# One second-layer bias for all experts, applied in the shared network: a 16-row fp32 product in place of a bias product in every expert block

## The chip, the cores and the metric

The kernel runs on one core of one Trainium2 chip. The metric is the device time of one execution in microseconds (us). Three runs of the kernel before took 1665.55 to 1667.02 us, with a median of 1666.43 us. All matrix products run on TensorE (PE in the profile; its weight loads are PEld). VectorE is DVE, ScalarE is ACT, GpSimd is POOL, and SP only issues transfers.

## The reference, cut to what matters

The program is a sandwich: a mixture-of-experts layer, an attention-like layer, and the same mixture-of-experts layer again. Each expert layer adds half of this to its input (4096 tokens of 256 features, 15 experts, 3 of them used per token):

```python
logits = xt @ gate_w.T
scores = jax.nn.softmax(logits, axis=-1)
topk_w, topk_idx = jax.lax.top_k(scores, TOPK)
topk_w = topk_w / (jnp.sum(topk_w, axis=-1, keepdims=True) + 1e-20)
comb = jnp.zeros((T, E), xt.dtype).at[jnp.arange(T)[:, None], topk_idx].add(topk_w)
...
a = jax.nn.gelu(g, approximate=False) * xh * geglu_mult[:, None, :]
yexp = jnp.einsum('etf,edf->etd', a, fc2_w) + fc2_b[:, None, :]
y = jnp.einsum('etd,te->td', yexp, comb)
...
as_ = jax.nn.gelu(gs, approximate=False) * xs * s_geglu_mult
ys = as_ @ s_fc2_w.T + s_fc2_b
return (y + ys).reshape(s, b, d)
```

The experts' second bias `fc2_b` reaches a token as the sum over its three experts of share times bias, that is `comb @ fc2_b`, a product with 15 rows. The shared network's second bias `s_fc2_b` is added to every token with share 1.

## The kernel before, in words

`phase_experts` runs twice, as m1 and as m2, with the attention phase between. It has two stages with a barrier behind each.

The first stage is `route`. Tokens come in 8 chunks of 512 (`NC` chunks of `TC` = 4 tiles of 128). In its first part each chunk is normalized, transposed and scored. Then it runs the shared network chunk by chunk (`turn`): `fc1(c, f)` for f = 0 to 3 are products of 512 columns, and `fc2` of the chunk before stands behind `fc1(c, 1)`. Both split their fp32 operands in two fp32r parts, three products for one (`products`). `fc2` fills `py` for four tiles, 12 products of 256 columns each, and starts each tile with one bf16 bias product: `ones3` (three rows of ones, the rest zero) times the last part of `bias`, which holds every bias split in three bf16 rows. ACT applies Gelu and splits (`a_high`), DVE multiplies and splits (`a_low`), ACT copies `py` out (`halve`) and stores it (`store`). At the same time POOL scatters the rows of `xg` into blocks by expert, 192 indirect transfers, with 15 more in m1. A row of `xg` holds 256 features, the token's number, and 15 halved shares. The stage ends when every engine has come to the barrier; POOL and ACT are the last.

The second stage is `experts`: 110 blocks of 128 rows. For block b PE turns the rows of block b+1 (`turn_x`), does `fc1` of b (8 fp32 products of 128 columns; an fp32 product stands in the trace as two records), and `fc2` of b-1: a bf16 bias product, then two fp32 products of 256 columns. ACT copies weights, transposed rows and shares and applies Gelu; DVE multiplies and scales by the share; POOL adds the rows into the sum in memory with one indirect transfer a block.

The bias rows are made once, in m1: DVE splits them (`split_bias`), SP sends them to memory and back. All order is written by hand with semaphores: `s_y`, `s_a`, `s_alo`, `s_acc` and so on count finished steps. `tag` m1 is `first`.

Of the kernel before, what the change touches and what calls it, by code (L numbers as in the profile page):

```python
# [13 lines left out]
P = 128  # L14
# [28 lines left out]
RW = D + 1 + E  # L43
GE = 32
W1 = KD * 2 * F + 2 * KF
NBIAS = E * D + D
B2, BS2 = 0, E * D
# [39 lines left out]
def macaron_kernel(nc, x, mu_x, W_x1, W_x2, x_biasT, W_r, W_w1, W_w2, b_w2, W_k, W_v, W_g, u, gn_w, gn_b,  # L87
# [4 lines left out]
    with ctx:  # L92
# [24 lines left out]
        bias_dram = dram("bias_scratch", (3, NBIAS), BF16)  # L117
# [10 lines left out]
        ones3 = sb("ones3", [P, P], BF16)  # L128
# [5 lines left out]
        bias = sb("bias", [P, NBIAS], BF16)  # L134
# [18 lines left out]
        def route(tag, x_src, w1, w2, sums):  # L153
            first = tag == "m1"

            def s(n):
# [3 lines left out]
            s_cst, s_ident, s_braw, s_bpart, s_bout, s_bin = (  # L160
                s(n) for n in ("cst", "ident", "braw", "bpart", "bout", "bin"))
# [9 lines left out]
            with ExitStack() as sc:  # L171
# [56 lines left out]
                psS = ps(f"{tag}_psS", [P, P], scope=sc)  # L228
# [15 lines left out]
                if first:  # L244
                    braw = w2[0:E + 1, raw:raw + D]
                    bpart = w2[0:E + 1, raw + D:raw + D + 3 * D // 2].bitcast(BF16).rearrange("e (n d) -> e n d", n=3)

# [9 lines left out]
                def _(sp):  # L257
# [8 lines left out]
                    if first:  # L266
                        sp.wait_ge(s_gate, 1)
                        sp.dma_start(gate[:, :, 0:E], gate_wT.rearrange("(k p) e -> p k e", p=P)).then_inc(s_gate, 16)
                        sp.dma_start(braw[0:E, :], fc2_b[:, :]).then_inc(s_braw, 16)
                        sp.dma_start(braw[E:E + 1, :], s_fc2_b.rearrange("(o d) -> o d", o=1)).then_inc(s_braw, 16)  # L270
# [41 lines left out]
                def _(pool):  # L312
# [9 lines left out]
                    if first:  # L322
                        pool.memset(zero[:, :], 0.0).then_inc(s_cst, 1)
                        pool.memset(bias[:, :].bitcast(U32), 0).then_inc(s_cst, 1)
                        pool.memset(ones[:, :], 1.0).then_inc(s_cst, 1)
                        pool.memset(ones3[:, :], 0.0).then_inc(s_cst, 1)
                        pool.wait_ge(s_cst, 5)
                        pool.affine_select(out=tri[:, :], in_=ones[:, :], compare_op=ALU.is_gt, fill=0.0,
                                           base=0, pattern=[[1, P]], channel_multiplier=-1).then_inc(s_cst, 1)
                        for n, r in enumerate((0, 32, 64)):  # L330
                            pool.wait_ge(s_cst, 6 + n)
                            pool.memset(ones3[r:r + 1, :], 1.0).then_inc(s_cst, 1)
# [9 lines left out]
                    if first:  # L342
                        pool.wait_ge(s_cst, 9)
                    pool.wait_ge(s_iota, 1)
                    for c in range(NC):
                        norm(c)
                        if c == 0:
                            pool.wait_ge(s_normp, 1)
                            pool.iota(xg_i[:, :, D], pattern=[[P, NT]], base=0, channel_multiplier=1).then_inc(s_iota, 1)
# [9 lines left out]
                            pool.wait_ge(s_iota, 6 if first else 5)  # L359
# [22 lines left out]
                def _(dve):  # L382
# [21 lines left out]
                    def find(c):  # L404
# [11 lines left out]
                        if c == 0:  # L416
                            dve.wait_ge(s_iota, 5)
# [5 lines left out]

                    def split_bias():
                        dve.wait_ge(s_braw, 2 * 16)
                        for n in range(3):
                            if n:
                                ch.link(dve.tensor_tensor(braw[:, :], braw[:, :], bpart[:, n - 1, :], ALU.subtract))
                            dve.tensor_copy(bpart[:, n, :], braw[:, :]).then_inc(s_bpart, 1)
                            dve.wait_ge(s_bpart, n + 1)  # L430
# [128 lines left out]
                    for c in range(NC + 3):  # L559
# [6 lines left out]
                        if c == 1 and first:  # L566
                            split_bias()
# [1283 lines left out]
```

## Time and profile before

| | |
|---|---|
| median of three runs | 1666.43 us |
| the profiled execution, its own time | 1659.68 us |
| its span, first to last instruction | 1658.0 us |
| PE busy | 1408.0 us, 85% of the span |
| DVE, ACT, POOL busy | 904.0, 823.0, 892.2 us |
| mean granted TensorE clock | 0.917 of full speed |

All times of the trace are counted from the first instruction of the profiled execution. Its stages are: route of m1 up to 222.7 us, blocks of m1 up to about 569, attention up to about 1046, route of m2 up to 1262.2, blocks of m2 up to about 1608, and a last phase of transfers and sums. A busy matrix engine is not one at its peak, since records of neighbouring products overlap; what a product costs is the distance from its start to the start of the next.

### The profile page before, as it was taken

The numbers are of one execution on the slowest core, as the hardware profiler recorded it, in microseconds if no ns is written. First come the engines' busy times: TensorE is split into PE (matmuls) and PEld (weight loads), VectorE is DVE, ScalarE is ACT, GpSimd is POOL, SyncE is SP. The second block draws the span as 40 slices with busy tenths as digits, with TensorE's granted clock in tenths as the row PEclk, the third lists the DMA queues.
The fourth block names the chain that finished last, engine by engine and source line by source line (L and its number), as shares of the span: only waits on it lengthen the run. The fifth ranks groups of instructions, "written<-read, shape, count | busy, mean of one in ns | idle before, by whom it ended". The sixth has DMA issues, their size and how long they took to land. (4 is left out here: it accounts for less than half of the span.)

```text
span 1658.0 us, 29302 instructions
## 1 busy us (share of the span) xinstructions
PE 1408.0 (85%) x8822; PEld 1116.4 (67%) x8823; DVE 904.0 (55%) x2164; ACT 823.0 (50%) x1707; POOL 892.2 (54%) x733
## 2 busy tenths in 40 slices
PE   4699979999999469999999985468997999999940
PEld 3478869999999324355544553347887999999940
DVE  6854413333333138999999996477442333333322
ACT  4333346666666235565455642343434666666620
POOL 3377725554555336678877784127761555555530
PEclk9899989999999768899899997589998999999975
DMA  8355635555555421011022000406663555555547
GB/s 290 116 204 181 233 83 93 91 91 90 90 91 92 85 82 51 13 64 45 19 64 64 26 26 26 153 32 225 220 211 74 92 91 91 91 91 91 92 85 252
DMA packets 152571, 174.29 MB, mean 105 GB/s; under 512 B 19811, under 2 KB 137603, under 8 KB 152419
## 3 DMA queue, kind: packets, MB, share of 16 engines
q1 hardware_dynamic: 98198, 102.96, 20.4%
q0 software_dynamic: 41616, 57.69, 20.3%
q10 hardware_dynamic: 12672, 12.58, 2.2%
q8 instruction: 43, 0.70, 0.2%
q14 instruction: 42, 0.34, 0.1%
HBM read 92.58 MB, written 84.80 MB: 107 GB/s over the span
## 5 line engine op out<-in xcount | busy, mean ns | idle before, releaser
L927 PE MATMUL m_eph<-m_exT,m_ew1s 128*128 128x128 f32 x3520 | 431.7, 276 | 0.0
L927 PEld LDWEIGHTS m_eph<-m_exT,m_ew1s 128*128 128x128 f32 x3520 | 413.2, 193 | 0.4 <-issue 0.2
L829 POOL DMA_INDIRECT sum_scratch<-m_ey,m_esidx x165 | 256.5, 1555 | 289.5 <-DVE m_esidx L880 282.5
L889 DVE SCALAR_TENSOR_TENSOR m_eaT<-m_eph,m_ew1s,m_ege 128x128 f32<-128x128 f32 x440 | 134.1, 347 | 410.0 <-ACT m_ege L855 410.0
L855 ACT ACTIVATE m_ege<-m_eph,m_ew1s 128x128 f32<-128x128 f32 x440 | 137.5, 363 | 218.0 <-PE m_eph L927 217.1
L840 ACT ACTIVATE m_ew1s<-m_w 128x1028 f32 x220 | 233.0, 1059 | 25.3 <-issue 13.4
L362 POOL DMA_INDIRECT xg_scratch<-m_xg,m_pos x192 | 198.2, 1032 | 78.3 <-issue 58.2
L938 PE MATMUL m_epy<-m_w,m_eaT 128*128 x880 | 226.6, 380 | 0.0
L722 PE MATMUL m_ph<-m_xTs,m_ws1s 128*128 128x512 f32 x768 | 185.4, 400 | 11.2 <-DVE m_aT L547 11.2
L1173 POOL TENSOR_TENSOR t_P<-t_S,t_rT 128x512 f32<-128x512 f32 x128 | 163.2, 1282 | 55.9 <-DVE t_S L1277 42.0
L722 PEld LDWEIGHTS m_ph<-m_xTs,m_ws1s 128*128 128x128 f32 x768 | 146.2, 193 | 45.3 <-DVE m_aT L547 8.4
L1277 DVE TENSOR_TENSOR_SCAN t_S<-t_dec,t_S,t_psV 128x512 f32<-128x512 f32 x128 | 163.9, 1280 | 6.7
L938 PEld LDWEIGHTS m_epy<-m_w,m_eaT 128*128 128x128 f32 x880 | 150.0, 190 | 13.9
L829 POOL DMA_INDIRECT x_scratch<-m_ey,m_esidx x55 | 85.7, 1558 | 76.5 <-DVE m_esidx L880 76.2
L1150 POOL TENSOR_TENSOR t_xi<-t_tm,t_yT 128x512 f32<-128x512 f32 x80 | 88.9, 1118 | 67.8 <-DVE t_tm L1259 61.4
L1664 PEld LDWEIGHTS t_psV<-ident,t_rep 128*128 128x128 f32 x512 | 60.7, 149 | 91.6 <-issue 72.5
L898 DVE TENSOR_SCALAR m_ey<-m_epy,m_eshare 128x256 f32<-128x256 f32 x220 | 104.6, 475 | 2.3 <-PE m_epy L938 2.3
L722 PE MATMUL m_py<-m_ws2s,m_aTs 128*128 128x256 f32 x768 | 104.8, 295 | 0.0
L1664 PE MATMUL t_psV<-ident,t_rep 128*128 128x128 f32 x512 | 87.0, 297 | 20.4 <-DVE t_S L1277 18.9
L917 PE MATMUL m_epT<-ident,m_exg 128*128 128x128 f32 x440 | 85.2, 276 | 18.9 <-DMA m_exg<-xg_scratch 18.9
L722 PEld LDWEIGHTS m_py<-m_ws2s,m_aTs 128*128 128x128 f32 x768 | 99.4, 196 | 0.0
L917 PEld LDWEIGHTS m_epT<-ident,m_exg 128*128 128x128 f32 x440 | 62.0, 142 | 41.6 <-DMA m_exg<-xg_scratch 20.1
(193 smaller groups left out, 1926.2 us busy)
## 6 DMA issues: line engine op xcount, KB each, us to landing
m_exg<-xg_scratch SPq DMA_DIRECT2D x220, 136.0 KB, 2.2
m_w<-in_fc_wT SPq DMA_DIRECT2D x30, 512.0 KB, 5.1
sum_scratch<-m_xr ACTq DMA_DIRECT2D x16, 512.0 KB, 5.1
t_part<-sum_scratch SPq DMA_DIRECT2D x16, 512.0 KB, 5.7
m_w<-in_fc_wT SPq DMA_DIRECT2D x30, 256.0 KB, 6.5
m_xg<-in_x SPq DMA_DIRECT2D x8, 512.0 KB, 7.1
x_scratch<-t_x SPq DMA_DIRECT2D x8, 512.0 KB, 2.9
t_xr<-x_scratch SPq DMA_DIRECT2D x8, 512.0 KB, 3.9
```

What stands on the lines that cost most here:

```text
L362: pool.indirect_dma_start(out=xg_dram[:, :], out_offset=bass.IndirectOffsetOnAxis(ap=idx, axis=0), in_=rows, in_offset=None).then_inc(s_sc ...
L722: last = pe.matmul(dst, left(i, n), right(j, n), start=start and t == 0, stop=t == len(terms) - 1)
L829: pool.indirect_dma_start(out=sums[b % 2][:, :], out_offset=bass.IndirectOffsetOnAxis(ap=sidx[b % R][:, 0:1], axis=0), in_=y[b % R][:, :], ...
L840: act.activation(w1s[q % R][:, :], w1[:, bass.ds(e * W1, W1)], ACT.Copy).then_inc(s_w1, 1)
L855: last = act.activation(ge[q % 2][:, f, :], ph[q % 2][:, KF + f, :], ACT.Gelu, bias=w1s[q % R][:, b1 + KF + f:b1 + KF + f + 1])
L889: last = dve.scalar_tensor_tensor(aT[q % 2][:, f, :], ph[q % 2][:, f, :], w1s[q % R][:, b1 + f:b1 + f + 1], ge[q % 2][:, f, :], ALU.add, A ...
L917: last = pe.transpose(pT[q % 2][:, k, :], xg[q % R][:, k * P:(k + 1) * P], ident[:, :])
L927: last = pe.matmul(ph[q % 2][:, f, :], w1s[q % R][:, k * 2 * F + f * P:k * 2 * F + (f + 1) * P], xT[q % 2][:, k, :], start=k == 0, stop=k ...
L938: last = pe.matmul(py[q % 2][:, :], aT[q % 2][:, k, :], w2[:, bass.ds(e * (KF * D) + k * D, D)], start=False, stop=k == KF - 1)
L1173: pool.tensor_tensor(Pr[v % 8][:, :], St[:, v, 0:C], rT[n % 2][:, :], ALU.mult).then_inc(S["P"], 1)
L1277: dve.tensor_tensor_scan(St[:, v, 1:C + 1], dec[n % 2][:, :], psV[v % 2][:, :], St[:, v, 0:1], ALU.mult, ALU.add).then_inc(S["S"], 1)
L1664: last = pe.transpose(psV[v % 2][:, i * P:(i + 1) * P], rep[v % 4][:, i, :], ident[:, :])
```

## The change

The bias product leaves the blocks, 110 in each of m1 and m2. In exchange a row of `xg` gets one more column, 0.5, ahead of the halved shares. In the shared network PE transposes these 16 columns for each of a chunk's four tiles (`turn_shares`), ACT copies the four transposed pieces out of `psS`, doubled, into `shT` (`keep_shares`), and the first product of each tile in `fc2` becomes `shT` (16 rows by 128 tokens, fp32) times `b2` (16 rows: the shared bias, then the 15 experts' biases). The splitting of the biases into bf16 parts and their way through memory go. Rows of `xg` grow from 1088 to 1092 bytes.

```diff
-RW = D + 1 + E
+RW = D + 2 + E
...
-        ones3 = sb("ones3", [P, P], BF16)
...
-        bias = sb("bias", [P, NBIAS], BF16)
+        b2 = sb("b2", [E + 1, D])
...
-                psS = ps(f"{tag}_psS", [P, P], scope=sc)
+                psS = ps(f"{tag}_psS", [P, C], scope=sc)
+                shT = small("shT", [E + 1, C])
...
-                        sp.wait_ge(s_cst, 9)
+                        sp.wait_ge(s_cst, 2)
                         sp.dma_start(xg_dram[NF * P:NB * P, :].rearrange("(b p) d -> p b d", p=P),
                                      bcast(zero[:, :], 1, NB - NF)).then_inc(s_tail, 16)
-                        sp.wait_ge(s_bpart, 3)
-                        for n in range(3):
-                            sp.dma_start(bias_dram[n].rearrange("(e d) -> e d", d=D), bpart[:, n, :]).then_inc(s_bout, 16)
-                        sp.wait_ge(s_bout, 3 * 16)
-                        for n, r in enumerate((0, 32, 64)):
-                            sp.dma_start(bias[r:r + 1, :], bias_dram[n:n + 1, :]).then_inc(s_bin, 16)
                         sp.dma_start(sums[1][0:T, :].rearrange("(p i) d -> p (i d)", p=P),
                                      x_src.rearrange("(p i) d -> p (i d)", p=P)).then_inc(s_copied, 16)
...
-                        pool.memset(bias[:, :].bitcast(U32), 0).then_inc(s_cst, 1)
...
+                            pool.memset(xg[:, :, D + 1:D + 2], 0.5).then_inc(s_iota, 1)
...
-                        if c == 1 and first:
-                            split_bias()
...
+                    def keep_shares(c):
+                        act.wait_ge(s_sT, c + 1)
+                        after(act, s_y, c)
+                        act.activation(shT[:, :], psS[0:E + 1, :], ACT.Copy, scale=2.0).then_inc(s_shT, 1)
...
                             elif c:
                                 a_high(c - 1, KFS - 1)
+                                keep_shares(c - 1)
...
+                    keep_shares(NC - 1)
                     a_high(NC - 1, KFS - 1)
...
+                    def turn_shares(c):
+                        if c in (0, halves[1][0] // TC):
+                            pe.wait_ge(s_comb, 1 if c == 0 else 2)
+                        if c == 0:
+                            pe.wait_ge(s_scsb, NC)
+                        after(pe, s_shT, c)
+                        for i in range(TC):
+                            last = pe.transpose(psS[0:E + 1, i * P:(i + 1) * P], xg[:, c * TC + i, D + 1:RW], ident[:, :])
+                        last.then_inc(s_sT, 1)
...
+                        pe.wait_ge(s_shT, c + 1)
                         pe.wait_ge(s_alo, (c + 1) * KFS)
                         after(pe, s_acc, c)
                         for t in range(TC):
-                            pe.matmul(py[:, t, :], ones3[:, :], bias[:, BS2:NBIAS], start=True, stop=False)
+                            pe.matmul(py[:, t, :], shT[:, t * P:(t + 1) * P], b2[:, :], start=True, stop=False)
...
                         for f in range(KFS):
                             fc1(c, f)
+                            if f == 0 and c:
+                                turn_shares(c - 1)
                             if f == 1 and c:
                                 fc2(c - 1)
...
+                    turn_shares(NC - 1)
                     fc2(NC - 1)
...
-                        pe.matmul(py[q % 2][:, :], ones3[:, :], bias[:, bass.ds(e * D + B2, D)], start=True, stop=False)
                         for k in range(KF):
                             last = pe.matmul(py[q % 2][:, :], aT[q % 2][:, k, :],
                                              w2[:, bass.ds(e * (KF * D) + k * D, D)],
-                                             start=False, stop=k == KF - 1)
+                                             start=k == 0, stop=k == KF - 1)
```

On PE, in the shared network, one chunk stood like this before (L722 with `m_ph` is `fc1`, with `m_py` it is `fc2`, L743 the bias product; only the first two of four tiles are shown):

```order
L722 MATMUL m_ph<-m_xTs,m_ws1s 128x512 x48
L743 MATMUL m_py<-bias,ones 128x256
L722 MATMUL m_py<-m_ws2s,m_aTs 128x256 x12
L743 MATMUL m_py<-bias,ones 128x256
L722 MATMUL m_py<-m_ws2s,m_aTs 128x256 x12
```

And now, on the same engine at the same place (L701 is what L722 was, L720 the transposes of the shares, L733 the new bias product):

```order
L701 MATMUL m_ph<-m_xTs,m_ws1s 128x512 x36
L720 MATMUL m_psS<-ident,m_xg 16x128 x4
L701 MATMUL m_ph<-m_xTs,m_ws1s 128x512 x12
L733 MATMUL m_py<-b,m_shT 128x256
L701 MATMUL m_py<-m_ws2s,m_aTs 128x256 x12
L733 MATMUL m_py<-b,m_shT 128x256
L701 MATMUL m_py<-m_ws2s,m_aTs 128x256 x12
```

Four transposes have come between the third and the fourth part of `fc1`, and the bias product has kept its place ahead of each tile with other operands.

On PE in the blocks, from one block's rows to the next block's `fc2`, this stood before (L917 is `turn_x`, L927 `fc1`, L936 the bias product, L938 `fc2`; ISA and REGISTER_ALU rows compute addresses):

```order
L917 MATMUL m_epT<-ident,m_exg 128x128 x2
L927 MATMUL m_eph<-m_exT,m_ew1s 128x128 x8
L936 REGISTER_ALU x2
L936 ISA
L936 MATMUL m_epy<-bias,ones 128x256
L938 ISA
L938 MATMUL m_epy<-m_w,m_eaT 128x256
L938 ISA
L938 MATMUL m_epy<-m_w,m_eaT 128x256
```

And now:

```order
L910 MATMUL m_epT<-ident,m_exg 128x128 x2
L920 MATMUL m_eph<-m_exT,m_ew1s 128x128 x8
L930 REGISTER_ALU x2
L930 ISA
L930 MATMUL m_epy<-m_w,m_eaT 128x256
L930 ISA
L930 MATMUL m_epy<-m_w,m_eaT 128x256
```

The bias product and one address computation are gone; the rest stands as it was.

## Rows read from the trace of the kernel before

**Rows 1.** Windows: us, busy by engine (count), PEclk, DMA share, GB/s.

```profile
332.00:432.00 100.00, 100.00 (x776) 94.58 (x775) 37.89 (x134) 64.93 (x169) 51.85 (x34) 1.00 0.57 91
...
111.02:128.17 17.15, 17.15 (x102) 14.93 (x101) 7.51 (x12) 6.81 (x10) 13.09 (x14) 1.00 0.55 198
...
1241.38:1258.00 16.62, 13.53 (x78) 11.83 (x76) 4.87 (x9) 4.68 (x8) 0.00 (x0) 0.90 0.16 33
```

**Rows 2.** Timeline, one block of m1: start us, us, engine, line, operation.

```profile
303.63 0.27 PE L936 MATMUL m_epy<-bias,ones 128*128 x1
...
303.74 1.03 PE L938 MATMUL m_epy<-m_w,m_eaT 128*128 x4
303.83 0.62 ACT L855 ACTIVATE m_ege<-m_eph,m_ew1s 128x128 f32<-128x128 f32 x2 [1.04 <-PE m_eph L927]
...
304.49 0.61 DVE L889 SCALAR_TENSOR_TENSOR m_eaT<-m_eph,m_ew1s,m_ege 128x128 f32<-128x128 f32 x2 [1.85 <-ACT m_ege L855]
304.61 0.38 PE L917 MATMUL m_epT<-ident,m_exg 128*128 128x128 f32 x2
...
304.82 1.95 PE L927 MATMUL m_eph<-m_exT,m_ew1s 128*128 128x128 f32 x16
...
306.61 0.27 PE L936 MATMUL m_epy<-bias,ones 128*128 x1
```

**Rows 3.** Timeline of PE, one tile of fc2.

```profile
123.01 0.64 PE L722 MATMUL m_py<-m_ws2s,m_aTs 128*128 128x256 f32 x4
123.49 0.28 PE L743 MATMUL m_py<-bias,ones 128*128 128x256 bf16 x1
...
125.06 0.28 PE L743 MATMUL m_py<-bias,ones 128*128 128x256 bf16 x1
```

**Rows 4.** Attention phase: timelines of PE and of its weight loads.

```profile
753.78 1.45 PE L1528 MATMUL t_psA<-t_xi,t_wk 128*128 128x512 f32 x3
755.16 1.12 PE L1592 MATMUL t_psA<-t_lowT,t_wx 32*128 32x512 f32 x2
756.21 0.60 PE L1641 MATMUL t_psA<-t_uhead,t_rk 128*128 128x128 f32 x3
...
755.15 0.29 PEld L1592 LDWEIGHTS t_psA<-t_lowT,t_wx 32*128 32x128 f32 x2 [0.76 <-issue]
756.21 0.52 PEld L1641 LDWEIGHTS t_psA<-t_uhead,t_rk 128*128 128x128 f32 x4 [0.76 <-issue]
```

**Rows 5.** Attention phase, timeline of PE around products of 32 weight columns.

```profile
720.83 1.06 PE L1674 MATMUL t_psO<-t_P,t_headsum 128*32 128x512 f32 x8
721.82 0.33 PE L1664 MATMUL t_psV<-ident,t_rep 128*128 128x128 f32 x1
```

**Rows 6.** Timeline of PE: the idle times of the shared network, m1 and m2.

```profile
100.31 4.62 PE L722 MATMUL m_ph<-m_xTs,m_ws1s 128*128 128x512 f32 x12 [2.72 <-DVE m_aT L547]
...
1249.97 0.28 PE L743 MATMUL m_py<-bias,ones 128*128 128x256 bf16 x1 [2.95 <-DVE m_aTs L540]
...
1252.24 2.51 PE L722 MATMUL m_py<-m_ws2s,m_aTs 128*128 128x256 f32 x12
...
1254.63 1.67 PE L722 MATMUL m_py<-m_ws2s,m_aTs 128*128 128x256 f32 x12
```

**Rows 7.** The barrier behind route (L171), m1 and then m2: ns min/median/max, first and last start.

```profile
L171 POOLq DRAIN  x1: 9133/9133/9133, 213.4 to 213.4; - x1
L171 ACTq DRAIN  x1: 8/8/8, 217.5 to 217.5; - x1
...
L171 POOLq DRAIN  x1: 7902/7902/7902, 1241.9 to 1241.9; - x1
...
L171 ACTq DRAIN  x1: 8/8/8, 1262.1 to 1262.1; - x1
```

**Rows 8.** Timeline of ACT, last chunk of m2.

```profile
1248.56 0.63 ACT L633 ACTIVATE m_aTs<-m_aT 128x512 fp32r<-128x512 f32 x1 [0.30 <-DVE m_aT L547]
```

**Rows 9.** Timeline, first part of route in m1.

```profile
18.14 0.22 DVE L407 COPY m_w<-m_py 128x60 f32<-128x60 f32 x1 [3.19 <-PE m_py L704]
```

More of the change, by code:

```diff
@@ L159, in route @@
                 s(n) for n in ("w", "gm", "ws", "ws2", "iota", "wfold", "gate", "copied"))
-            s_cst, s_ident, s_braw, s_bpart, s_bout, s_bin = (
-                s(n) for n in ("cst", "ident", "braw", "bpart", "bout", "bin"))
+            s_cst, s_ident, s_b2, s_sT, s_shT = (s(n) for n in ("cst", "ident", "b2", "sT", "shT"))
             s_x = [s(f"x{c}") for c in range(NC)]
@@ L323, in _ @@
                         pool.memset(zero[:, :], 0.0).then_inc(s_cst, 1)
-                        pool.memset(bias[:, :].bitcast(U32), 0).then_inc(s_cst, 1)
                         pool.memset(ones[:, :], 1.0).then_inc(s_cst, 1)
-                        pool.memset(ones3[:, :], 0.0).then_inc(s_cst, 1)
-                        pool.wait_ge(s_cst, 5)
+                        pool.wait_ge(s_cst, 3)
                         pool.affine_select(out=tri[:, :], in_=ones[:, :], compare_op=ALU.is_gt, fill=0.0,
                                            base=0, pattern=[[1, P]], channel_multiplier=-1).then_inc(s_cst, 1)
-                        for n, r in enumerate((0, 32, 64)):
-                            pool.wait_ge(s_cst, 6 + n)
-                            pool.memset(ones3[r:r + 1, :], 1.0).then_inc(s_cst, 1)
                     def norm(c):
@@ L342, in _ @@
                     if first:
-                        pool.wait_ge(s_cst, 9)
+                        pool.wait_ge(s_cst, 4)
                     pool.wait_ge(s_iota, 1)
@@ L358, in _ @@
                                           allow_small_or_imprecise_dtypes=True).then_inc(s_iota, 1)
-                            pool.wait_ge(s_iota, 6 if first else 5)
+                            pool.wait_ge(s_iota, 7 if first else 6)
                     def send(idx, rows):
@@ L416, in find @@
                         if c == 0:
-                            dve.wait_ge(s_iota, 5)
+                            dve.wait_ge(s_iota, 6)
                         ch.link(dve.tensor_tensor(
@@ L422, in find @@
                         dve.tensor_tensor(many[:, cs, :], rank[:, cs, :], hot[:, 2, cs, :], ALU.add).then_inc(s_hot, 1)
[L424 to L430, printed above, removed]
                     def soften(n):
@@ L607, in scored @@
                         after(act, s_lg, c - 1)
-                        act.activation(scT[c % 2], psS[:, :], ACT.Copy).then_inc(s_scsb, 1)
+                        act.activation(scT[c % 2], psS[:, 0:P], ACT.Copy).then_inc(s_scsb, 1)
                     def soft_part(n):
@@ L696, in scores @@
                             for i in range(TC):
-                                last = pe.matmul(psS[i * GE:(i + 1) * GE, :], gate[:, k, :], xT[c][:, k, i * P:(i + 1) * P],
+                                last = pe.matmul(psS[i * GE:(i + 1) * GE, 0:P], gate[:, k, :], xT[c][:, k, i * P:(i + 1) * P],
                                                  start=k == 0, stop=k == KD - 1)
@@ L738, in fc2 @@
                             if first:
-                                pe.wait_ge(s_bin, 3 * 16)
+                                pe.wait_ge(s_b2, 2 * 16)
+                        pe.wait_ge(s_shT, c + 1)
                         pe.wait_ge(s_alo, (c + 1) * KFS)
@@ L755, in _ @@
                         pe.wait_ge(s_ident, 2)
-                        pe.wait_ge(s_cst, 9)
+                        pe.wait_ge(s_cst, 4)
                         pe.wait_ge(s_gate, 17)
```

16 lines of the change are left out of this document (5 added, 11 removed).

## The prediction, as it stood before the changed kernel ran

> **What bounds the kernel now.** I read the windows by stage first. In the blocks PE is busy for all of a window of 100 us at the full clock, and so it is for the whole of a chunk of the shared network, 17.15 us [rows 1]. In both places the change adds or removes PE work, so start-to-start distances of PE's products are the currency, and the timeline gives them. The next question is who ends each stage, because a longer PE chain costs only from the point where it is last.
>
> In the blocks one block takes 306.61 - 303.63 = 2.98 us, and PE has no idle time in it [rows 2]. ACT waits 1.04 us a block for PE and DVE 1.85 us for ACT; the smaller of these waits is about ten times what the change takes from a block, so neither becomes late by it. POOL is busy 51.85 of 100 us there.
>
> **What leaves the blocks.** The bias product costs PE the distance from its start to that of the next product, 303.74 - 303.63 = 0.11 us [rows 2]. The weights of the product behind it are loaded under the one ahead: between the fp32 products of `fc1`, 16 records from 304.82 to 306.61, that works at 0.11 us a record, so the same load fits under the last record of `fc1`. There are 220 blocks: 220 x 0.11 = **24.2 us gained**. From below, it could be less if the weight load of `fc2` is exposed once a block: an exposed load, see below, is 0.10 us [rows 4], which would eat nearly all of it. I take the full value, since neighbouring fp32 products with new weights show no such gap.
>
> **What comes into `fc2` of the shared network.** A tile takes 125.06 - 123.49 = 1.57 us now. Its 12 products come at 0.12 us each ((0.64 - 0.28) / 3 for the row of four), 1.44 us, so the bf16 bias product costs 0.13 us a tile [rows 3]. The new one has fp32 operands, thus two records of 256 columns. In the blocks such records come at (304.61 - 303.74) / 4 = 0.217 us [rows 2], so two are 0.43 us. This alone is +0.30 us a tile.
>
> But the new product uses 16 rows of the array between products that use 128. The trace of before has no 16-row product; the nearest rows are the attention phase's products on a part of 32 rows, which also stand alone between full ones [rows 4]. Three full records of 512 columns last 1.45 us with a single one at 0.59 us, thus 0.43 us apart; after them the small product should start 1.29 us later and starts 1.38 us later: 0.09 us for the change of shape. Its two records should last 0.86 us and last 756.21 - 755.16 = 1.05 us: 0.19 us more. Behind it, three full records of 128 columns last 0.60 us where at their usual distance (0.11 us, as in the blocks) they would last 0.28 + 0.22 = 0.50 us: 0.10 us more. Together a small product between full ones costs 0.38 us beyond its stream. The weight loads show why: each of the two loads at a change of shape starts only when its own product does, after 0.76 us of idle [rows 4], while the others run ahead under the product before. So at both changes the array first runs empty (0.09 us), and then a load is exposed (0.10 us).
>
> A new tile therefore costs 0.43 + 0.38 - 0.13 = +0.68 us. With 32 tiles in each of m1 and m2 that is 21.8 us in each. The two ends of this unknown are 0.30 us a tile (no cost of shape, 9.6 us a phase) and 0.68; I take the upper one, since 16 and 32 rows differ less than 32 and 128, and the product stands between full ones each time, as there.
>
> The page "TensorEngine Tiling (Array Packing)" of the Trainium skill, section Key Properties, says that a change of the tiling mode, not of the tile alone, drains TensorE. The trace agrees: 0.09 us at each change. By that rule alone a sandwiched product would cost two drains, 0.18 us, and the sum would be that of the second rival. The skill's page "TensorE: Matmul & The Clock Gate", section LDWEIGHTS, has the load time grow with the columns of the weights and not with their rows, columns over 1.2 GHz: an estimate from it for 128 columns is 0.107 us, near the 0.10 us that the rows show exposed, and by it 16 rows would be no cheaper to load than 32.
>
> **The transposes.** Four a chunk, each with 128 moving columns in fp32. Such transposes take (304.82 - 304.61) / 2 = 0.11 us each in the blocks [rows 2]. They have only 16 weight columns, another shape again. Around products of 32 weight columns the attention phase loses about 0.1 us at each change: two passes of 0.43 us over its column groups take 721.82 - 720.83 = 0.99 us, 0.13 over [rows 5]. With 0.09 us in, 0.09 us out and 0.10 us for the exposed weights behind, the four cost 0.44 + 0.28 = 0.72 us a chunk. Of the eight groups of a phase that of chunk 1 falls into a wait of PE for DVE of 2.72 us, and the last into one of 2.95 us [rows 6]; that of chunk 0 stands ahead of an `fc1` that waits for DVE too, by my reading of the timeline. Five are on the path: 3.6 us a phase. Ends: 5 x 0.44 = 2.2 and 8 x 0.72 = 5.8 us.
>
> **ACT's copy** of `shT`, 512 elements a row, is as long as a split step, 0.63 us [rows 8]. In the chunks it fits in front of the next Gelu: ACT is busy 6.81 of 17.15 us [rows 1]. In the last chunk it stands ahead of the last split step, for which ACT waits 0.30 us now [rows 8]: 0.63 - 0.30 = +0.3 us a phase.
>
> **Who ends route.** In m2 ACT is the last at the barrier, at 1262.1, and POOL's drain of 7.9 us from 1241.9 is long over. In m1 POOL is last: its drain begins at 213.4 and lasts 9.1 us, to 222.6, while ACT, at the end of PE's chain, is there at 217.5 [rows 7]. So in m1 the first 5.1 us of a longer chain cost nothing.
>
> **The start.** DVE splits the biases ahead of 11 us, and at 18.14 it waits 3.19 us for PE [rows 9]: what it saves ends in that wait. The transfers for the bias, POOL's fills and the wider rows stand under other work too; one more POOL fill is added. I cost them at nothing; should POOL's scatters in m1 be slower with rows of 1092 bytes, that is covered now by PE's longer chain.
>
> **The sum.** Route grows by 21.8 + 3.6 + 0.3 = 25.7 us. m1 pays 25.7 - 5.1 = 20.6, m2 25.7: +46.3. Less 24.2 for the blocks: **+22.1 us**. On the profiled execution, 1659.7, that is 1681.8 us; on the median of the runs shown, 1666.4, which lies 6.7 us above it, 1688.5 us: 1.3% slower.
>
> **The rivals.**
>
> *Shape costs nothing with 16 rows* (the small product streams like any other, its weights loaded ahead). Then fc2 costs 64 x 0.30 = 19.2, the transposes 10 x 0.44 = 4.4, ACT's copy 0.6; less 5.1 and 24.2 it is -5.1 us: 1661.3 us, faster. It decides from the point where a tile costs less than about 0.38 us beyond today, at 4.4 us for the transposes: (24.2 + 5.1 - 4.4 - 0.6) / 64. Against it stand the attention rows, where each change of shape is seen [rows 4, 5].
>
> *Only the drain, no exposed load.* A tile costs 0.43 + 0.18 - 0.13 = 0.48, 30.7 us in all; transposes 10 x 0.62 = 6.2; copies 0.6; less 5.1 and 24.2: +8.2, 1674.6 us. It would be so if 16 rows of weights were loaded quickly or ahead. Against it: the load after the small product has full weights in any case.
>
> *The blocks do not get shorter*, by an exposed weight load or by a partner that turns out to be tight. Then +46.3 us: 1712.7. For it: weight loads are busy 94.6% of the blocks [rows 1]. Against it: PE's distances there are those of its columns, and all partners wait for it by a microsecond or more.
>
> *The clock.* Behind the idle time of 2.95 us a tile of fc2 takes longer than later ones, 2.51 us against 1.67 [rows 6], and the granted clock of that stretch is 0.90 instead of 1.00 [rows 1], so part of it ran at 1.2 GHz instead of 2.4. The transposes now stand in that gap and may lessen the fall; or four longer tiles run in the slow stretch. I allow 2 us a phase to either side; it moves none of the cases to the other side.
>
> **How the numbers follow.** About 0.2% (3.3 us) is what a measurement of this kernel can tell from no change. Chances: the forecast with both costs of shape, 0.76 (1680 to 1697 by the ends of the transposes, the clock and an error of 0.02 us on each of 64 tiles); only the drain 0.08; no cost of shape 0.06; blocks not shorter 0.04; the rest, 0.06, lies around these. Only the case without a cost of shape ends faster. The range leaves out the two far rivals and reaches towards the drain alone: 1677 to 1698.
>
> **What would show it.** In the profile after, one block should take 2.87 us start to start; a tile of fc2 2.25 us, with some 0.21, 0.32 and 0.30 us as the distances into, within and out of the small product; the chunk of the shared network should take 17.15 + 2.7 + 0.7 = 20.6 us; and ACT, not POOL, should come last to the barrier of m1. Distances of 0.22 us for the small product's records with none before or behind would prove the first rival; blocks at 2.98 us the third.

## The result, and the profile after

| | before | after |
|---|---|---|
| median, us | 1665.99 (1656.43 to 1667.02, 4 runs) | 1692.78 (1686.06 to 1695.94, 4 runs) |
| profiled execution, us | 1659.68 | 1695.91 |
| its span, us; mean granted clock | 1658.0; 0.917 | 1694.2; 0.903 |

The ratio is 1.0168, with a 95% interval of 1.0117 to 1.022, which lies wholly above 1: slower, by 26.8 us between the medians. The forecast was 1688.5 us, so the measured time is 4.3 us above it and inside the range.

Each stage ends at a barrier. From the last engine's drain at one barrier to the last at the next, the profiled executions give (us):

| stage | before | after | difference | forecast |
|---|---|---|---|---|
| route, m1 | 222.6 | 247.1 | +24.5 | +20.6 |
| blocks, m1 | 346.1 | 334.1 | -12.0 | -12.1 |
| attention | 476.8 | 480.1 | +3.3 | 0 |
| route, m2 | 216.6 | 247.1 | +30.5 | +25.7 |
| blocks, m2 | 345.2 | 334.0 | -11.2 | -12.1 |
| the rest | 50.7 | 51.8 | +1.1 | 0 |

The difference of attention is no work of the change: over the twelve profiled kernels of this case the stage took from 474.8 to 481.0 us, without a pattern by edit. The profiled executions differ by 36.2 us in all and by 31.8 without attention and the rest, where the medians differ by 26.8. The profiled execution of the kernel before is one of its short ones, 6.3 us under its median, and that of the changed kernel lies 3.1 us above its own. The four timed executions of the changed kernel have spans of 1694.2, 1684.3, 1687.9 and 1694.2 us at clocks of 0.903, 0.911, 0.909 and 0.906, so the short ones are those with more time at 2.4 GHz; more on that below.

Windows of the changed kernel: a chunk period of `fc1`, transposes and `fc2`, 100 us of blocks, and the last `fc2` of m1 and of m2 (columns as in rows 1).

```profile
111.02:131.41 20.39, 20.39 (x111) 16.30 (x110) 7.50 (x12) 7.28 (x11) 15.82 (x16) 1.00 0.56 188
332.00:432.00 100.00, 100.00 (x769) 94.76 (x769) 39.30 (x140) 67.88 (x175) 53.10 (x36) 1.00 0.59 94
226.87:243.00 16.13, 16.07 (x56) 12.50 (x56) 0.00 (x0) 0.03 (x1) 0.00 (x0) 0.50 0.00 1
1288.17:1304.20 16.03, 16.00 (x56) 12.43 (x56) 0.00 (x0) 0.00 (x0) 0.00 (x0) 0.50 0.00 1
```

PE is busy for all of a chunk and of the blocks, as in [rows 1], only longer in the one (20.39 for 17.15 us) and with more blocks per 100 us in the other. The last two lines are new: PE is just as busy there, yet its granted clock is 0.50 from end to end, which is the level of 1.2 GHz.

**A block.** The timeline answers to [rows 2].

```profile
259.09 1.03 PE L930 MATMUL m_epy<-m_w,m_eaT 128*128 x4
259.29 0.63 ACT L848 ACTIVATE m_ege<-m_eph,m_ew1s 128x128 f32<-128x128 f32 x2 [0.93 <-PE m_eph L920]
...
259.95 0.61 DVE L882 SCALAR_TENSOR_TENSOR m_eaT<-m_eph,m_ew1s,m_ege 128x128 f32<-128x128 f32 x2 [1.75 <-ACT m_ege L848]
259.95 0.38 PE L910 MATMUL m_epT<-ident,m_exg 128*128 128x128 f32 x2
...
260.17 1.95 PE L920 MATMUL m_eph<-m_exT,m_ew1s 128*128 128x128 f32 x16
...
261.96 0.60 PE L930 MATMUL m_epy<-m_w,m_eaT 128*128 x2
```

From 259.09 to 261.96 are 2.87 us, where it was 2.98. Everything behind the removed product stands as before (the transposes 0.86 us after it, `fc1` at 0.22 behind those), and ACT and DVE each wait 0.1 us less for their releaser, 0.93 and 1.75 us: neither became late.

**A tile of `fc2`**, in the timeline of PE and at the end in that of its weight loads ([rows 3] before).

```profile
148.10 0.69 PE L733 MATMUL m_py<-b,m_shT 16*128 16x256 f32 x2
148.72 1.69 PE L701 MATMUL m_py<-m_ws2s,m_aTs 128*128 128x256 f32 x12
150.34 0.69 PE L733 MATMUL m_py<-b,m_shT 16*128 16x256 f32 x2
```

The second record of the small product by itself, and the last full product of the tile:

```profile
148.42 0.37 PE L733 MATMUL m_py<-b,m_shT 16*128 16x256 f32 x1
...
150.13 0.28 PE L701 MATMUL m_py<-m_ws2s,m_aTs 128*128 128x256 f32 x1
```

```profile
148.10 0.29 PEld L733 LDWEIGHTS m_py<-b,m_shT 16*128 16x128 f32 x2 [0.35 <-issue]
148.72 1.49 PEld L701 LDWEIGHTS m_py<-m_ws2s,m_aTs 128*128 128x128 f32 x12 [0.33 <-issue]
```

The tile takes 150.34 - 148.10 = 2.24 us (2.25 over four tiles), 148.72 - 148.10 = 0.62 of it from the small product's start to that of the next. Into the small product the distance is 150.34 - 150.13 = 0.21 us, within it 148.42 - 148.10 = 0.32, out of it 148.72 - 148.42 = 0.30: the three that the prediction named. Both loads at a change of shape start with their own product, after 0.33 to 0.35 us in which nothing is loaded: the sign that the attention phase had shown in [rows 4]. The `fc2` of the next chunk starts 20.39 us after this one.

**The transposes**, timeline of PE in the same chunk:

```profile
144.81 0.60 PE L720 MATMUL m_psS<-ident,m_xg 128*16 128x128 f32 x4
145.16 1.17 PE L701 MATMUL m_ph<-m_xTs,m_ws1s 128*128 128x512 f32 x4
```

From the first transpose to the next `fc1` are 0.35 us. The whole cost is read from the period: 20.39 - 17.15 - 4 x 0.68 = 0.52 us a chunk.

**The last `fc2` of m1**, timeline of PE:

```profile
223.66 0.60 PE L720 MATMUL m_psS<-ident,m_xg 128*16 128x128 f32 x4
226.87 1.19 PE L733 MATMUL m_py<-b,m_shT 16*128 16x256 f32 x2 [2.62 <-issue]
227.99 2.93 PE L701 MATMUL m_py<-m_ws2s,m_aTs 128*128 128x256 f32 x12
230.85 0.79 PE L733 MATMUL m_py<-b,m_shT 16*128 16x256 f32 x1
```

A tile takes 230.85 - 226.87 = 3.98 us. In [rows 6] the later tiles had come back to 1.67 us for their row of twelve; here none does, in m1 as in m2.

**The barrier**, m1 and m2 in one row each (ns min/median/max, first and last start):

```profile
L166 POOLq DRAIN  x2: 7902/8518/9133, 217.1 to 1256.7; - x2
...
L166 ACTq DRAIN  x2: 8/8/8, 247.1 to 1308.4; - x2
```

ACT now comes last in both, at 247.1 in m1, 20.9 us after POOL's drain ends (217.1 + 9.1), where in [rows 7] POOL was 5.1 us later than ACT.

### The profile page after: what moved, and what is told of

It is laid out like the page before. It is cut to its first block and busy times, and to the rows that moved or that the text cites. A ratio compares the mean times of both kernels' runs of the same rounds, so it can differ in the third digit from the quotient of the medians.

```text
span 1694.2 us, 28918 instructions
## 1 busy us (share of the span) xinstructions
PE 1454.2 (86%) x8730; PEld 1129.7 (67%) x8731; DVE 900.2 (53%) x2159; ACT 830.9 (49%) x1723; POOL 891.5 (53%) x730
## 5 line engine op out<-in xcount | busy, mean ns | idle before, releaser
L701 PE MATMUL m_ph<-m_xTs,m_ws1s 128*128 128x512 f32 x768 | 188.4, 402 | 9.6 <-DVE m_aT L521 9.6
L701 PEld LDWEIGHTS m_ph<-m_xTs,m_ws1s 128*128 128x128 f32 x768 | 145.7, 193 | 42.3 <-DVE m_xTs L509 6.7
L701 PEld LDWEIGHTS m_py<-m_ws2s,m_aTs 128*128 128x128 f32 x768 | 104.7, 207 | 23.8 <-issue 23.8
L701 PE MATMUL m_py<-m_ws2s,m_aTs 128*128 128x256 f32 x768 | 118.5, 308 | 0.0
L514 DVE TENSOR_TENSOR m_aTs<-m_aT,m_aTs 128x512 fp32r<-128x512 f32 x64 | 43.8, 684 | 108.2 <-ACT m_aTs L610 108.2
L610 ACT ACTIVATE m_aTs<-m_aT 128x512 fp32r<-128x512 f32 x64 | 40.0, 625 | 124.0 <-PE m_py L701 118.4
```

What stands on the lines that cost most here:

```text
L701: last = pe.matmul(dst, left(i, n), right(j, n), start=start and t == 0, stop=t == len(terms) - 1)
```

## Experiments

Each kernel was timed in turn with the kernel before; those of one group shared its runs, whose medians were 1666.2, 1659.8 and 1664.5 us in the three groups. The changed kernel itself stands at 1.0168. The groups are the first four, the next four, and the last two. Between groups neither times nor ratios compare to better than about 0.4%: in the second group all seven executions of the kernel before had a mean granted clock of 0.915 to 0.919 (1657.9 to 1661.2 us), in the other two they had from 0.907 to 0.919 (1657.5 to 1670.2 us, one of 4958.6 us left out). What decides below is read from the traces.

### 1. The same product over all 128 rows

```
-        b2 = sb("b2", [E + 1, D])
+        b2 = sb("b2", [P, D])
-                shT = small("shT", [E + 1, C])
+                shT = small("shT", [P, C])
```

Both are filled with zeros first; rows 0 to 15 then hold what they held.

> The changed kernel, with the transposed shares and the table of second biases padded with zero rows from 16 to 128 rows: the fp32 bias product keeps its stream of 0.43 us but now has the shape of the products around it. Theory A (the change of shape costs 0.38 us a token tile: a drain on the way in and on the way out, and two exposed weight loads): the fc2 tile falls from 2.25 to 1.87 us, so 64 x 0.38 = 24 us less than the changed kernel, about 1668; if the small products are also what held the last fc2 of each phase at the 1.2 GHz level, another 5 to 11 us come back and the time is 1658 to 1664. Rival B (the 0.38 us belongs to fp32 beside fp32r, or to fp32's two passes, whatever the rows): tile 2.25 us, about 1693, last fc2 still at granted clock 0.50.

1656.39 us, ratio 0.9941 (0.9921 to 0.9961). Timeline of PE, a tile in the same chunk:

```profile
144.55 0.60 PE L741 MATMUL m_py<-b,m_shT 128*128 128x256 f32 x2
...
146.41 0.38 PE L741 MATMUL m_py<-b,m_shT 128*128 128x256 f32 x1
```

and windows over its last `fc2` in m1 and m2:

```profile
217.17:224.70 7.53, 7.53 (x56) 7.26 (x56) 0.00 (x0) 0.00 (x0) 0.00 (x0) 1.00 0.01 2
1260.92:1268.50 7.58, 7.58 (x56) 7.26 (x56) 0.00 (x0) 0.00 (x0) 0.00 (x0) 1.00 0.01 2
```

The tile is 1.86 us, with the same two fp32 records: zero rows make it 0.39 us shorter. That is the cost of shape and nothing else, since the type, the records and the stream stay. The last `fc2` runs at the full clock from its first product, 7.5 us in place of 16. The route stages take 229.0 and 229.7 us, 18.1 and 17.4 less than in the changed kernel. Of that, 8.3 to 8.4 us fall behind the start of the last `fc2` (4 x 0.39 = 1.6 from its tiles, the rest from its clock), and 9 to 10 us ahead of it, of which 9.3 us stand in the 24 tiles from chunk 1 on (24 x 0.39 = 9.4). Theory A holds in both its parts, and rival B is out. The time is 1.6 us under the range expected, since the clock gave back more than the 11 us allowed: 2 x (8.4 - 1.6) = 13.6 us.

### 2. The small products next to each other

```
+                        tile(0, True, False)
+                        tile(2, True, False)
+                        shared_bias(0, False)
+                        shared_bias(2, False)
+                        shared_bias(1, True)
+                        shared_bias(3, True)
+                        tile(1, False, True)
+                        last = tile(3, False, True)
```

> The changed kernel, with the four 16-row bias products of a chunk standing next to each other between the products of tiles 0 and 2 and those of tiles 1 and 3, so that the shape changes twice a chunk and not eight times. Theory A (cost per change of shape): a chunk's fc2 falls from 9.0 to 4 x 1.87 + 0.38 = 7.86 us, 16 x 1.14 = 18 us less than the changed kernel, about 1675; with the full clock back in the last fc2 of each phase 1664 to 1669. Rival B (each fp32 product costs 0.81 us wherever it stands): fc2 of a chunk stays at 9.0 us and the time at 1693. The tail tells further: if its granted clock is still 0.50 with one change of shape per chunk, the small products between full ones are not what holds it.

1662.84 us, ratio 0.9985 (0.9968 to 1.0001), 1.2 us under the range expected. Timeline of PE:

```profile
146.53 1.99 PE L737 MATMUL m_py<-b,m_shT 16*128 16x256 f32 x8
148.45 1.22 PE L701 MATMUL m_py<-m_ws2s,m_aTs 128*128 128x256 f32 x8
```

Eight 16-row records take 148.45 - 146.53 = 1.92 us up to the next full product, the change back included, where two alone take 0.62. The `fc2` of chunks follows at a period of 19.24 us against 20.39, so 1.15 us a chunk are saved; 1.14 was worked out. The cost is per change of shape, and not per small product. The last `fc2` is at the full clock too, with the same 16-row products in it:

```profile
217.85:225.80 7.95, 7.95 (x56) 7.23 (x56) 0.00 (x0) 0.00 (x0) 0.00 (x0) 1.00 0.01 2
1262.16:1270.10 7.94, 7.94 (x56) 7.23 (x56) 0.00 (x0) 0.00 (x0) 0.00 (x0) 1.00 0.01 2
```

So small products between full ones hold the clock down there only where they stand alone.

### 3. The blocks' part alone

```
-                        pe.matmul(py[q % 2][:, :], ones3[:, :], bias[:, bass.ds(e * D + B2, D)], start=True, stop=False)
```

> The kernel before with only the bias product of the blocks' second layer taken out and nothing put in its place, so the experts' second bias is missing from the output. Theory: the block goes from 2.98 to 2.87 us, 220 x 0.11 = 24.2 us less, about 1641.8, all of it in the two stages of blocks (12.1 us each), routing phases unchanged. Rival: part of the gain in the changed kernel came from elsewhere, or the blocks hit a lower clock without the product: less than 15 us.

1640.17 us, ratio 0.9849 (0.9824 to 0.9874): 26.0 us less than its kernel before, with an interval of 21 to 29, for 24.2 expected. Timeline of PE:

```profile
259.03 1.03 PE L937 MATMUL m_epy<-m_w,m_eaT 128*128 x4
...
261.90 0.38 PE L937 MATMUL m_epy<-m_w,m_eaT 128*128 x1
```

The block takes 2.87 us again, the two stages 334.6 and 333.3, and route 223.6 and 216.7, as before. The step stands by itself. The kernel leaves out the experts' second bias.

### 4. The product in fp32r, stacked over 128 rows

```
-                shT = small("shT", [E + 1, C])
+                shT = small("shT", [P, C], FP32R)
-                            pe.matmul(py[:, t, :], shT[:, t * P:(t + 1) * P], b2[:, :], start=True, stop=False)
+                            pe.matmul(py[:, t, :], shT[:, t * P:(t + 1) * P], b2s[:, :], start=True, stop=False)
```

Rows 0 to 15 and 32 to 47 of `shT` hold the shares' high part, rows 64 to 79 their low part, the others zero; `b2s` has the matching parts of the table.

> The changed kernel, with the shared layer's bias product as one 128-row fp32r product per token tile: rows 0 to 15 hold the shares' high part against the table's high part, rows 32 to 47 the high part against the table's low part, rows 64 to 79 the shares' low part against the high part, the rest zero. ScalarE copies twice and VectorE forms the low part once per chunk. The shape never changes and the stream is about that of the bf16 product of the kernel before. Theory A: tile back at about 1.57 us; what is left of the cost is the transposes, 0.57 us a chunk (in the first phase under the 5 us by which GpSimd's drain came later), and about 1 us at each phase's end: 24.2 saved in blocks less 5 to 8, so 1647 to 1650, and a last fc2 at the clock of the kernel before. Rival C (the low clock in the last fc2 comes from the transposes and the wait for the copies ahead of it, not from the small products inside): granted clock 0.50 there again, 5 us more per phase, about 1657 to 1660.

1649.45 us, ratio 0.9898 (0.9872 to 0.9924): the fastest of the versions that compute the whole. Timeline of PE:

```profile
145.71 0.36 PE L762 MATMUL m_py<-b2s,m_shT 128*128 128x256 f32 x1
...
147.33 0.28 PE L762 MATMUL m_py<-b2s,m_shT 128*128 128x256 f32 x1
...
163.57 0.36 PE L762 MATMUL m_py<-b2s,m_shT 128*128 128x256 f32 x1
```

The first tile of a chunk takes 147.33 - 145.71 = 1.62, the others 1.55 us, and the period is 163.57 - 145.71 = 17.86 us, 0.71 over the kernel before: 0.52 for transposes, the rest short waits at the start of `fc2`. Windows over the last `fc2` of m1, of the kernel before and then of this one:

```profile
205.37:213.10 7.73, 7.73 (x52) 7.51 (x52) 0.00 (x0) 0.00 (x0) 4.85 (x5) 0.78 0.35 120
```

```profile
215.33:223.10 7.77, 7.77 (x52) 7.75 (x52) 0.00 (x0) 0.00 (x0) 1.56 (x2) 0.78 0.11 39
```

The granted clock is 0.78 in both, and in m2 of both as well, so rival C, a clock of 0.50 again, is out. In m1 the stage ends with POOL's drain once more:

```profile
L169 POOLq DRAIN  x2: 7902/8518/9133, 219.0 to 1241.3; - x2
L169 ACTq DRAIN  x2: 8/8/8, 227.5 to 1262.3; - x2
```

219.0 + 9.1 = 228.1 against 227.5 for ACT.

### 5. Transposes and copy kept, the product left out

```
-                            pe.matmul(py[:, t, :], shT[:, t * P:(t + 1) * P], b2[:, :], start=True, stop=False)
```

> The changed kernel without the bias product of the shared layer (both second biases are missing from the output), but with the transposes of the shares and ScalarE's copy of them kept. It separates what the transposes and the copy cost from what the product costs. Theory: the fc2 tile is 1.44 us, a chunk about 4 x 1.44 + 4 x 2.62 + 0.57 = 16.6 us plus or minus 0.2; against the kernel before, 24.2 less from the blocks, 64 x 0.13 = 8.3 less from the tiles, and 4 to 6 more from transposes and copies: 1637 to 1639. The product itself then cost the changed kernel 1692.8 - 1638 = 55 us, of which 52 is 64 x 0.81 and the rest the clock of the two tails. Rival: the transposes also cost clock or delay fc1, so that they are worth over 8 us: above 1641.

1641.56 us, ratio 0.9885 (0.9869 to 0.9902), thus 1.15% or 19 us under the kernel before, where 27 to 29 had been worked out. By this run's time the rival would be right; by its profile it is not, and my sum was wrong in two places. The kernel leaves out both second biases. Timeline of PE, the starts of two successive `fc2`:

```profile
141.01 5.92 PE L701 MATMUL m_py<-m_ws2s,m_aTs 128*128 128x256 f32 x48
...
158.15 0.40 PE L701 MATMUL m_py<-m_ws2s,m_aTs 128*128 128x256 f32 x2
```

The period is 158.15 - 141.01 = 17.14 us: 17.15 before, less 4 x 0.13 for the bf16 products, plus 0.5 for the transposes. That confirms 0.52 us a chunk, but it also shows that nothing is gained per chunk: the 8.3 us credited for tiles are eaten by the transposes, where my sum had kept 2 to 4 of them (and had left 0.4 us a chunk out of the period). And the gain of the last `fc2`'s clock (1.00 here) cannot be seen in m1:

```profile
L166 ACTq DRAIN  x2: 8/8/8, 217.5 to 1255.1; - x2
L166 POOLq DRAIN  x2: 7902/8518/9133, 217.5 to 1237.0; - x2
```

POOL's drain, which began at 213.4 before, begins at 217.5 and ends the stage at 226.7, 4.1 us later than before: m1 grew where the sum had it shrink. POOL issues its scatters one behind another at 1.3 us, and over the kernels here its drain began between 213.4 (kernel before, and experiment 10) and 219.0 (experiment 4). In the changed kernel it began at 217.1 and was covered.

### 6 and 7. Where the low clock of the last `fc2` comes from

```
+                        r = P if c == NC - 1 else E + 1
                         for t in range(TC):
-                            pe.matmul(py[:, t, :], shT[:, t * P:(t + 1) * P], b2[:, :], start=True, stop=False)
+                            pe.matmul(py[:, t, :], shT[0:r, t * P:(t + 1) * P], b2[0:r, :], start=True, stop=False)
```

That is experiment 6, on top of the zero-padded tables of experiment 1; in 7 the condition is `E + 1 if c == NC - 1 else P`.

> The changed kernel with zero-padded 128-row tables as in the first experiment, but chunks 0 to 6 of each phase still use only rows 0 to 15; only the last chunk's four bias products use all 128 rows. Chunk period 20.4 us as in the changed kernel. It tells where the 1.2 GHz level of the last fc2 comes from. Theory L (the 16-row products inside the last fc2 itself keep the level down): the last fc2 of each phase runs at the 2.4 GHz level, 4 tiles of 1.87 = 7.5 us instead of 16; the time is 1692.8 - 2 x 8.5 = about 1676. Rival E (the products of the chunks before, ahead of the wait of 2.9 us, decide it): the last fc2 starts at granted clock 0.50 as in the changed kernel, for some or all of its tiles, and the time is 1681 to 1687 (four tiles at half clock 3.5 us or less each).

1679.69 us, ratio 1.0123 (1.0106 to 1.014), between the values of the two theories. Windows over the last `fc2` of m1 and m2:

```profile
226.87:235.80 8.93, 8.93 (x56) 8.56 (x56) 0.00 (x0) 0.00 (x0) 0.00 (x0) 0.83 0.01 2
1279.26:1286.80 7.54, 7.54 (x56) 7.25 (x56) 0.00 (x0) 0.00 (x0) 0.00 (x0) 1.00 0.01 2
```

> The reverse of the run before: chunks 0 to 6 of each phase use all 128 rows (tile 1.87 us), only the last chunk's four bias products use 16 rows. Theory L (the last fc2's own small products hold the level down): the last fc2 runs at granted clock 0.50, 4.0 us a tile, each phase 8.5 us longer than with full rows throughout, 1656.4 + 17 = about 1673. Rival E (what ran before the wait decides): the last fc2 runs at the full level, 2.25 us a tile, and the time is 1656.4 + 3 = about 1659.

1668.18 us, ratio 1.0057 (1.004 to 1.0073), between the values of the two theories again. Windows over the same stretches, and the timeline of PE at the start of the first:

```profile
215.58:229.80 14.22, 14.22 (x56) 11.25 (x56) 0.00 (x0) 0.00 (x0) 0.00 (x0) 0.57 0.01 1
1260.41:1274.90 14.49, 14.49 (x56) 11.53 (x56) 0.00 (x0) 0.00 (x0) 0.00 (x0) 0.55 0.00 1
```

```profile
215.58 0.66 PE L742 MATMUL m_py<-b,m_shT 16*128 16x256 f32 x2 [2.62 <-issue]
...
217.99 1.22 PE L742 MATMUL m_py<-b,m_shT 16*128 16x256 f32 x2
...
222.00 1.22 PE L742 MATMUL m_py<-b,m_shT 16*128 16x256 f32 x2
```

With small products only in the last `fc2`, the first tile still starts at the full clock (2.41 us, where 2.25 would be all at the full clock), and then the level falls to 1.2 GHz and stays: 4.01 us from 217.99 to 222.00. With small products only in the chunks before, m1 starts low and is back at the full level after its first tile, and m2 starts at the full level. So what keeps the level low for 16 us are the alone-standing small products of the last `fc2` itself, as theory L has it: 14.2 and 14.5 us against 8.9 and 7.5. Whether what ran before the wait bears on the level at the entry, as theory E has it, is not shown: the changed kernel enters low in both phases, experiment 7 high in both, but experiment 6 low in m1 and high in m2 with the same products ahead.

### 8. 64 rows

```
+                        r = 64
```

The product goes over `shT[0:r]` and `b2[0:r]`, as in experiments 6 and 7.

> The changed kernel with the bias product over 64 rows (16 filled, 48 zero) in every token tile, half of the array's rows. Theory S (any row count that is a smaller array shape than 128 pays): tile 2.25 us as with 16 rows, about 1693 with the last fc2 at half clock. Rival T (the cost goes with the rows in use): between 1.87 and 2.25 us.

1691.66 us, ratio 1.0179 (1.0153 to 1.0206), the same as with 16 rows. Timeline of PE:

```profile
148.11 0.70 PE L742 MATMUL m_py<-b,m_shT 64*128 64x256 f32 x2
...
150.36 0.70 PE L742 MATMUL m_py<-b,m_shT 64*128 64x256 f32 x2
```

2.25 us a tile, and route stages of 247.2 us in both phases, with the last `fc2` at a clock of 0.50. Theory S holds: half the rows cost as much as an eighth. Nor is it zeros as such that make the product of experiment 1 short, since 48 of these 64 rows are zero too. The Trainium skill, page "TensorEngine Tiling (Array Packing)", section Tiling Modes, counts 64 rows among the smaller configurations of the array, just as 32. The trace fits that: 2.25 us with 64 as with 16 rows, and 1.86 with 128.

### 9 and 10. The last chunk's transposes and copy moved forward

```
                             if f == 1 and c:
                                 fc2(c - 1)
+                                if c == NC - 1:
+                                    turn_shares(c)
...
                             if f == 2 and c:
                                 halve(c - 1)
+                                if c == NC - 1:
+                                    keep_shares(c)
```

On the stacked kernel of experiment 4 (where DVE's part of the shares moves too), and on the padded one of experiment 1.

> The stacked fp32r kernel (128-row fp32r bias product), with the last chunk's four transposes right behind the fc2 of the chunk before and its copies behind the halving of that chunk, so that neither stands between the last fc1 and the last fc2. Theory: TensorE's wait ahead of the last fc2 starts 0.5 us earlier and ends when the split of the last hidden columns is done, 1.0 us sooner after ScalarE's two copies are gone: 1 to 2 us less in the second phase, nothing in the first, where GpSimd's drain ends the stage (228.1): 1647.5 to 1648.5 against 1649.45. Rival: the copies now delay the Gelu of the last chunk and give it back: 1649.5 or more.

1650.61 us, ratio 0.992 (0.9896 to 0.9945), against 0.9898 without the move: no gain. Route in m2 took 222.4 us, 0.8 more than in experiment 4, and PE's wait ahead of the last `fc2` did not get shorter: from the start of the last chunk's last 24 products of `fc1` to that `fc2` it is 10.02 us, against 9.73. Timelines of ACT in m2, first of experiment 4 and then of this one, show why:

```profile
1246.04 0.69 ACT L640 ACTIVATE m_ge<-m_ph,m_bs 128x512 f32<-128x512 f32 x1 [0.59 <-PE m_ph L728]
```

```profile
1247.02 0.59 ACT L615 ACTIVATE m_shT<-m_psS 16x512 fp32r<-16x512 f32 x1
...
1247.63 0.69 ACT L641 ACTIVATE m_ge<-m_ph,m_bs 128x512 f32<-128x512 f32 x1
```

In experiment 4 the last Gelu waits for PE and starts 5.67 us after those products (1240.37); here it starts right behind the copies, 6.26 us after them (1241.37). The Gelu is the one that the rival named: the copies cost it 0.6 us, and half of that comes back behind it.

> The zero-padded 128-row fp32 kernel with the same move of the last chunk's transposes and copy. Theory: its wait of 2.89 us ahead of the last fc2 becomes about 3.4 us (as in the kernel before, where nothing stands between) and starts 0.55 us sooner, so that 0.5 to 1 us a phase is saved, 1655 to 1656, if the granted clock stays at the full level through the last fc2 as with the padded kernel. Rival: a longer idle stretch without transposes in it lets the clock fall as in the kernel before (first two tiles at 1.2 GHz, 2 to 3 us more a phase): 1658 to 1661.

1657.98 us, ratio 0.9964 (0.9947 to 0.998), against 0.9941: no gain either. From the `fc2` of chunk 6 to the last one it is 16.50 us, against 16.13 in experiment 1. Windows over the last `fc2`:

```profile
215.53:224.60 9.07, 9.07 (x56) 8.67 (x56) 0.00 (x0) 0.00 (x0) 0.00 (x0) 0.81 0.01 2
1259.75:1267.30 7.55, 7.55 (x56) 7.25 (x56) 0.00 (x0) 0.00 (x0) 0.00 (x0) 1.00 0.01 2
```

In m1 the clock fell at the entry, as the rival had it, in m2 it did not, within the same execution. The level at the entry is thus not settled by what the kernel does alone; with padded rows it came back in each phase that was profiled. Route in m2 took 227.0 us, 2.7 less than in experiment 1, but not by the move: 1.8 of it stand between the `fc2` of the first chunk and that of the second, where the granted clock was 1.00 and had been 0.93.

## Why the prediction was right, and where it was not

**Blocks.** -24.2 us was forecast; the profiled stages gave -12.0 and -11.2, and experiment 3 alone 26.0 (21 to 29). The period went from 2.98 to 2.87 as worked out. The third rival, blocks that do not get shorter, is out.

**The tile of `fc2`.** +0.68 us, from 1.57 to 2.25, is what the trace shows, and its split was right as well: streaming 0.30 (experiment 1 has 1.86 - 1.57 = 0.29), shape 0.38 (0.39 between experiment 1 and the changed kernel). So the reading of the attention rows, which had 32 rows and another number of columns, carried over to 16 rows, and to 64. The first rival (no cost of shape, 1661.3) and the second (drain alone, a tile at 2.05) are out; both halves of the cost show in the weight loads, which wait for their product at both changes.

**The transposes** were sized too high: 0.72 us a chunk forecast, 0.52 measured in the changed kernel and confirmed by experiment 5. The first transpose follows the last product of `fc1` without a visible gap, so the change to 16 weight columns did not cost what the rows of 32 columns in attention had suggested. Five a phase are 2.6 in place of 3.6 us. That those of chunks 1 and 7 stand in waits was right: from `fc2` of chunk 6 to that of chunk 7 the starts went from 14.83 to 17.60 us, 2.77 more, of which 2.72 are tiles.

**ACT's copy** in the last chunk cost 0.1 instead of 0.3 us a phase: from the last Gelu to the last split step it is 1.59 us now and 1.51 before.

**Who ends route.** ACT was last in m1, and the 5.1 us of slack were used up as forecast. For m1 the measured 24.5 us are 21.8 for tiles, 5.4 for the clock, less 5.1 that POOL covers, and a remainder of 2.4 in which the transposes stand (2.6 by themselves). For m2, 30.5 = 21.8 + 2.6 + 5.4 and a remainder of 0.7, small shifts at the start and in chunks 0 and 7.

**The clock is the step that failed.** The prediction's sum held no term for it; it allowed 2 us a phase to either side and named both signs. It read the fall behind the idle time in [rows 6] as something that passes within two tiles, and asked only whether the transposes would lessen it. In the changed kernel it does not pass: all four tiles ran at a granted clock of 0.50, 4.0 us each, 16.1 us for what at the full level is 9.0. The kernel before lost only 1.4 us in the same place (7.7 for 6.3). From the start of the last `fc2` to ACT's arrival at the barrier m1 took 217.5 - 205.37 = 12.1 us and now takes 247.1 - 226.87 = 20.2: 8.1 more, 2.7 of it for four longer tiles, so 5.4 us for the clock. That is some 11 us in both phases. Experiments 1 and 7 show that the small products between full ones do it, and experiment 2 that they do it only when each stands alone. It was offset in part by the oversized transposes and copy (2.4 us in all). How often the tails stay low in executions without a profile was not seen. The clocks of the changed kernel's four executions (0.903 to 0.911) let one expect that in some a tail recovered, and the kernel before was profiled in one of its short executions; either would help to explain why the medians differ by 5 us less than the profiled stages. That is argued, not shown.

**The sum.** +22.1 forecast, +31.8 in the stages that the change touches in one profiled execution, +26.8 between medians. The sign and the mechanism that decides it, 64 sandwiched products at 0.38 us, were right. That the total came so close is in part luck: the missed clock term and run-to-run variation lie on opposite sides.

## What to carry to other kernels

A product that used 16 or 64 rows of the array between neighbours of 128 cost its stream plus about 0.4 us when it stood alone between them. Fill the missing rows with zeros (1692.8 to 1656.4 us here, some 14 of it from the clock) or put the small products next to each other (1662.8), and only then compare it with what it replaces. Where many such products follow a wait of TensorE, look at the granted clock of that stretch separately: it may stay at the lower level while the engine looks fully busy.

## What the runs showed of the hardware that was not expected

- Being busy did not bring the clock back: PE was busy for 16.07 of 16.13 us at a granted clock of 0.50 with isolated 16-row products, and with isolated 64-row products in the same way (15.79 of 15.79 us at 0.50), whereas with 128 rows, or with the small products together, the same place ran at 1.00.
- Filling an operand with zero rows is faster than leaving them out: 1.86 against 2.25 us a tile.
- A change to 16 weight columns for four fp32 transposes costs 0.52 us a chunk in all, 0.35 of it from the first transpose to the next full product.
- The granted clock differs at an earlier wait too, and in both kernels: from the `fc2` of the first chunk to that of the second the kernel before took 23.12 us in m1 at 0.93 and 21.55 in m2 at 1.00, the changed kernel 25.94 and 24.36 at the same two clocks. So 1.6 us between two phases, or two executions, need not be work of an edit.
- POOL's drain behind the scatters takes 9.1 us in m1 and 7.9 in m2 in every kernel, and its start in m1 moved between 213.4 and 219.0 us, which makes a floor of 222.6 to 228.1 us for that stage.
